# Three-layer hybrid kernel: reciprocal deviations of the second stage's layernorms computed by GpSimd with a power instead of by ScalarE with a logarithm and an exponential

### Which function is being tuned?

```python
def _layernorm(x, axis=-1, eps=1e-5):
    m = jnp.mean(x, axis=axis, keepdims=True)
    v = jnp.var(x, axis=axis, keepdims=True)
    return (x - m) / jnp.sqrt(v + eps)

x = x + state_space(_layernorm(x))      # L0_attn_a
x = x + ffn(_layernorm(x))              # r = sigmoid(xr @ W_r); relu(xk @ W_k)**2 @ W_v
x = x + attention(_layernorm(x))        # 16 heads of 64, rope on q and k, causal softmax
x = x + ffn(_layernorm(x))
```

### Which lines change?

The Z item moves from ScalarE's walk of the list to GpSimd's. ScalarE computed ln(v + eps) and then exp(-0.5 times that); GpSimd adds eps and raises the sum to the power -0.5, with a constant tile of -0.5. The place in the list, the buffers and what waits for the result (`rs`) stay as they are; GpSimd waits in addition for the N item that last read the same column of `rs`.

```diff
@@ tiles_f
+    c.neghalf = al("neghalf", [128, 1], F32)
@@ pool_f
     s = c.s
+    c.f.nh.up(e.memset(c.neghalf, -0.5))
+    e.wait_ge(c.f.nh.sem, 1)
@@ pool_f_side
     kind, mg, g = it
+    if kind in ("Z2", "Z3"):
+        ln = LNI[kind[1], mg, g]
+        e.wait_ge(c.f.mv.sem, ln + 1)
+        if ln >= 4:
+            e.wait_ge(c.f.nm.sem, ln - 3)
+        rs = c.rs[:, ln % 4:ln % 4 + 1]
+        c.f.ve.up(e.tensor_scalar(rs, c.mv[:, 2 * (ln % 4) + 1:2 * (ln % 4) + 2], EPS, None, ALU.add))
+        e.wait_ge(c.f.ve.sem, ln + 1)
+        c.f.rs.up(e.tensor_tensor(rs, rs, c.neghalf, ALU.pow))
     if kind == "PM" and g >= 8:
@@ act_f_side
-    if kind in ("Z2", "Z3"):
-        ln = LNI[kind[1], mg, g]
-        rs = c.rs[:, ln % 4:ln % 4 + 1]
-        e.wait_ge(c.f.mv.sem, ln + 1)
-        c.f.ln.up(e.activation(rs, c.mv[:, 2 * (ln % 4) + 1:2 * (ln % 4) + 2], AF.Ln,
-                               bias=c.ebias[:, 0:1], scale=1.0))
-        e.wait_ge(c.f.ln.sem, ln + 1)
-        c.f.rs.up(e.activation(rs, rs, AF.Exp, bias=0.0, scale=-0.5))
-    elif kind == "T3":
+    if kind == "T3":
```

More of the change, by code:

```diff
@@ L1494, in signals_f @@
         c.s[n] = nc.alloc_semaphore("f_" + n)
-    c.f = signals(nc, "f", "one u s pv exp af df mv ln rs nm t1 rope dx mix hl halo ka res yc ds rd y mk")
+    c.f = signals(nc, "f", "one u s pv exp af df mv ve nh rs nm t1 rope dx mix hl halo ka res yc ds rd y mk")
 def side_bank(c, it):
```

### What does the profiler show before the change?

The page is one execution under the profiler, slowest core; times in us unless marked ns, Lnnn a source line. Parts: engine busy times, 40 slices in busy tenths (PEclk is TensorE's granted clock), DMA queues, the critical chain, the costliest instruction groups (busy, mean ns, idle before and its releaser), DMA issues.

```text
span 4045.5 us, 71670 instructions; the slowest of 8 cores (4011.2 to 4045.5 us)
## 1 busy us (share of the span) xinstructions
PE 3365.1 (83%) x20658; PEld 1471.1 (36%) x21034; DVE 2428.4 (60%) x3777; ACT 2280.0 (56%) x2996; POOL 444.4 (11%) x695
## 2 busy tenths in 40 slices
PE   3367988989988974767788889899999999999987
PEld 2234444444444442322233333333333333333333
DVE  5578686686686746666766565564535555434554
ACT  3346575575575522223354657678677677788841
POOL 0001121111111110011110201111010010000000
PEclk9589999999999998989999999999999999999999
DMA  4486334334343314544545555543554545543444
GB/s 140 146 279 188 109 92 127 107 92 121 110 101 107 88 45 156 202 126 157 177 160 185 173 176 153 202 152 130 185 169 159 187 142 190 187 152 132 163 160 167
DMA packets 214896, 606.09 MB, mean 150 GB/s; under 512 B 32128, under 2 KB 55808, under 8 KB 199552
## 3 DMA queue, kind: packets, MB, share of 16 engines
q1 hardware_dynamic: 167408, 441.67, 33.2%
q0 software_dynamic: 28688, 84.31, 7.3%
q10 hardware_dynamic: 18432, 75.51, 5.9%
HBM read 514.24 MB, written 119.01 MB: 157 GB/s over the span
## 4 chain that ended last, share of the span: by engine, by line
PE 34%; DVE 9%; issue 8%; ACT 7%; DMA 3%; DVEq 0%; ACTq 0%; POOL 0%; another core or an unknown queue 0%; SPq 0%; POOLq 0%
PE pA L1745 5%; PE pT L1671 4%; PE pT L1675 4%; PE pT L1658 4%; PE pB L1751 4%; ACT pt L1844 3%; PE pEF L1720 3%; PE pT L1688 3%; PE pT L1681 3%; PE pCD L1720 2%; DVE den L2012 2%; PE pT L1665 1%; DVE xrF L1960 1%; DVE t L1925 1%; DMA kh<-kst 1%
## 5 line engine op out<-in xcount | busy, mean ns | idle before, releaser
L1844 ACT ACTIVATE pt<-pEF,ebias 128x1024 bf16<-128x1024 f32 x576 | 615.1, 1068 | 604.7 <-PE pEF L1720 476.8
L1844 ACT ACTIVATE pt<-pCD,ebias 128x1024 bf16<-128x1024 f32 (+1 forms) x576 | 584.7, 1015 | 0.0
L1745 PE MATMUL pA<-pt,vb 128*64 128x512 bf16 (+3 forms) x2304 | 436.9, 377 | 31.4 <-POOL pt L1578 25.4
L1751 PE MATMUL pB<-pt,ones 128*64 128x512 bf16 (+3 forms) x2304 | 420.4, 366 | 0.0
L1042 DVE SCALAR_TENSOR_TENSOR acc<-xs,convw_sb,acc 128x512 f32<-128x512 bf16 x384 | 326.0, 849 | 38.5 <-ACT acc L955 8.1
L1671 PE MATMUL pT<-xkF,wsm 128*128 128x512 bf16 x972 | 254.8, 402 | 69.4 <-DVE xrF L1960 32.9
L761 PE MATMUL pB<-xnb,winm 128*128 128x512 bf16 x1052 | 261.0, 386 | 49.0 <-ACT sz L1004 39.1
L1658 PE MATMUL pT<-xn,wsm 128*128 128x512 bf16 x994 | 256.3, 385 | 47.2 <-DVE t L1925 34.8
L761 PE MATMUL pA<-xnb,winm 128*128 128x512 bf16 x1042 | 257.0, 386 | 32.3 <-DMA xnb<-xn_h 20.4
L1681 PE MATMUL pT<-wbg,kactF 128*128 128x512 bf16 x977 | 242.5, 383 | 49.3 <-DVE ogF L1985 31.6
L1675 PE MATMUL pT<-wbg,xrF 128*128 128x512 bf16 x973 | 252.0, 393 | 37.5 <-ACT xn2F L1796 14.4
(11 more groups left out here) (184 smaller groups left out, 5745.6 us busy)
## 6 DMA issues: line engine op xcount, KB each, us to landing
winm<-winb_h SPq DMA_DIRECT2D x238, 256.0 KB, 3.1
xa<-x SPq DMA_DIRECT2D x96, 512.0 KB, 8.0
xb<-x SPq DMA_DIRECT2D x96, 512.0 KB, 8.0
wsm<-wkb_h SPq DMA_DIRECT2D x128, 256.0 KB, 6.7
wbg<-wrb_h SPq DMA_DIRECT2D x32, 1024.0 KB, 6.4
wbg<-wfb_h SPq DMA_DIRECT2D x32, 1024.0 KB, 5.1
x<-xb POOLq DMA_DIRECT2D x64, 512.0 KB, 3.2
wsm<-wqkb_h SPq DMA_DIRECT2D x128, 256.0 KB, 2.8
```

Of the source, the lines that this page charges most:

```text
L1745: e.matmul(c.pb["A"][64 * half:64 * half + 64, off:512], c.vb[:, slot + kt * 128 + 64 * half:slot + kt * 128 + 64 * half + 64], c.pt[:, pt ...
L1751: ins = e.matmul(c.pb["B"][64 * half:64 * half + 64, off:512], c.ones64, c.pt[:, pt + half * 512:pt + half * 512 + 512 - off], start=(kt = ...
L1844: c.f.exp.up(e.activation(out, banks, AF.Exp, bias=c.ebias[:, 1:2], scale=0.125))
```

### What were the times without the change?

| | |
|---|---|
| time before, median of 3 runs | 4058.69 us (4045.69 to 4349.6) |
| the profiled execution | 4047.07 us |
| span of its slowest core | 4045.5 us (cores: 4011.2 to 4045.5) |
| mean granted TensorE clock of that core | 0.955 |
| busy over the span: PE, DVE, ACT, POOL | 3365.1, 2428.4, 2280.0, 444.4 us |
| busy from 1527 us to the end (2519 us): PE, DVE, ACT, POOL | 2163.44, 1382.07, 1476.26, 253.39 us |
| one exponential of a full pair of tiles on ScalarE (L1844) in that part | 1115 ns |

### Faster or slower?

The edit saved 1.6% of the run time.

| | before | after |
|---|---|---|
| time, median | 4053.88 us (4 runs) | 3986.86 us (4 runs) |
| ratio after/before | | 0.9839, 95% interval 0.9817 to 0.9861 |
| profiled execution, slowest core's span | 4045.5 us (core 2) | 3981.4 us (core 5) |
| the same core on both sides (core 5) | 4039.2 us | 3981.4 us |
| third part on core 5 (1520 to 4040 us before, 1518 to 3982 us after): busy PE / ACT / POOL | 2190.09 / 1475.81 / 256.10 us | 2177.47 / 1357.93 / 345.31 us |

The change made the kernel 1.6% faster, which is about 65 us.

The account below looks back on a forecast made before the run. TensorE was taken to bound the part from 1527 us on. About 18 us from its waits for ScalarE plus 10 through VectorE, less 0 to 5 on GpSimd, made about 25 off roughly 4050: 4026 us, range 3990 to 4060.

Parts of the forecast that it names:

- TensorE bounds this part, and only its idle time can be won: From 1527 us to the end: TensorE is busy 2163 of 2519 us, so only its 356 idle us can be won.
- The loads go, since tanh's table serves the exponential: ScalarE, same part: without a logarithm hardly a table load is left; 128 us less on ScalarE, mostly off the path.
- Half of two waits for ScalarE, 20.9 and 14.4 us, is won: about 18 us: TensorE's waits for exponentials (20.9 us) and copies of transposes (14.4 us), called its largest for ScalarE: half won, about 18 us.
- Some 10 us more through VectorE, which waited about 74 us for the deviations: VectorE waited 73.3 us for deviations; GpSimd delivers sooner, and perhaps 10 us reaches TensorE through earlier rope, gate and square work.
- GpSimd takes 0.2 to 0.5 us for each operation, hidden: GpSimd's 192 one-column operations: 40 to 100 us in all, hidden, 0 to 5 us lost between statistics and transposes.
- A slow power routine would queue up the masks, 4150 us: GpSimd's power takes some 5 us, 96 times, a fifth exposed as TensorE awaits masks: about 4150 us; slower by over 2%: 0.06.

### Why was the prediction wrong?

The main cause of the measured outcome: without a logarithm ScalarE's third part needs one function table instead of two in turn, and 62 loads of 1283 ns leave the path between exponentials and tanhs, where TensorE was waiting. TensorE's waits for exponentials and tanhs fell by 45 us, and with the stalls went drops of its granted clock. With the logarithm alone replaced by an identity, all else as before, the kernel took 0.9836 of the time (3983 to 3989 us); with a bare, unread logarithm put back into the changed kernel it took 4037.5 us; with all of ScalarE's old work put back unread, 0.9998 of the time before.

- *TensorE bounds this part, and only its idle time can be won.* Held for the most part. On core 5 TensorE is busy 2190 of 2520 us before and 2177 of 2464 after; of the 56 us between the two stretches 43 are idle time. The other 13 are busy time, which the prediction left out. Of these, 11 lie in one stretch of 3,868 matmuls in which the granted clock rose from 0.98 to 1.00, and at the place looked at TensorE had run at the lower clock level just after a stall.
- *The loads go, since tanh's table serves the exponential.* Held: 31 + 31 loads became 1, and ScalarE's busy time fell by 118 us in the part, where 128 were forecast.
- *Half of two waits for ScalarE, 20.9 and 14.4 us, is won: about 18 us.* This step failed and made the range miss. That waits for exponentials shrink with the loads was right; which waits count, and by how much they shrink, was not. Of the two that the prediction took, one, for copies of transposes, stayed at 14.2 us. It called them the largest, and left out a larger one, for the exponentials of the other pair of score banks, which stands in the same trace (core 2 before):

```profile
PE pCD L1720 <- ACT pt L1844: 15.0, 37, 0.6
```

It also left out the waits for tanhs, 12.8 us in their largest row. On core 5 the two rows for exponentials and this one for tanhs are 21.1 + 17.1 + 12.8 = 51.0 us before and 7.5 us after. With two smaller rows for tanhs it is 56.6 and 11.3 us, so four fifths went and not half. The prediction gave no reason for its half. In the trace the loads come in pairs around a tanh inside the attention's rounds; at the place looked at, exponentials that are 1.70 us apart without loads were pushed to 4.85 us apart, TensorE stood idle for 2.8 us, and the lower clock behind it cost some 1.4 us more.

- *Some 10 us more through VectorE, which waited about 74 us for the deviations.* Failed. That wait fell from 74.9 to 23.9 us on core 5 in the middle of the part, and no time that the runs can tell came of it. With ScalarE's work put back unread, VectorE's wait stayed short (22.0 us) and the time was that of before. With the logarithm replaced by an identity the wait was still 49.9 us over the whole part (24.4 us in the changed kernel), and the time was that of the changed kernel. Idle time of an engine off the path was taken for time of the kernel.
- *GpSimd takes 0.2 to 0.5 us for each operation, hidden.* Nearly held: 277 ns for the addition and 593 ns for the power, 84 us in all, and TensorE's wait for its masks stayed (25.1 us, then 24.3).
- *A slow power routine would queue up the masks, 4150 us.* It did not come about: the power took 593 ns and not 5 us.
- *4026 us, range 3990 to 4060.* The time was 3986.9 us: the right way, with about 65 us won where 25 were forecast.

The parts do not add up to the last microsecond. Between the two profiled executions core 5 gained 57.8 us, and the eight cores gained from 33.9 to 80.3 us.

### What carries over to other kernels?

Count the table loads of ScalarE and look where they stand: one function from another set, even on a single column, between two that share a set costs two loads, and its own busy time (here 0.3 us) says nothing of it. To price such a removal, add up every wait of the limiting engine for the engine that is relieved, small rows too, and check in the timeline which of them have a load in front. Here most of those went and none of the others. Look also at the limiting engine's granted clock behind its stalls: that came to some 11 us here. The cheap cure can be to change the function and not the engine. Here an identity and an exponential in place of the logarithm and the exponential gave the same gain, with GpSimd left out; they do not compute the deviation, and whether functions that do can be had without a second table was not tried.

### What did the runs show of the hardware that was not expected?

A table load in a busy stream cost hardly more than its own 1283 ns. On core 5 before, the tanh starts 3817.75 - 3815.34 = 2.41 us after the exponential ahead of it, with a load between; after the change the distance is 3760.24 - 3759.24 = 1.00 us, so the load cost 1.41 us. Of the 0.13 us beyond its own time, 0.11 is lost overlap: the load starts when the exponential has ended, where the tanh starts 0.11 us before the exponential's end. The Trainium skill ("ScalarE: Activation LUTs", section "What ACT_TABLE_LOAD costs") states 1283 ns for the load and 1380 ns more of drain; the trace agrees with the first figure and shows about 0.13 us in place of the second, and here the measurement decides.

In wall time, 62 loads with 96 bare logarithms put back into the changed kernel cost about 50 us, some 0.8 us a load, in a part where TensorE is busy for 88% of the time.

GpSimd's power of one column took 593 ns on average, against 277 ns for its addition of a constant to one column.
